# Attention heads transposed behind the key features instead of ahead of them

## What was changed

TensorE and ScalarE each get two calls in another order. The instructions and their waits stay the same.

```diff
 # TensorE, step p of a group
                             elif not last:
                                 v_half(p - GB, 0, xtn_hi, xtn_lo, use(g, first, last, f"v{p}"))
+                            if two:
+                                k_step((p + 2) % NP, u + 2, hi, lo)
                             if not (first and p < 2):
                                 ot_transposes((p - 2) % NP, u - 2, first and p == 2)
-                            if two:
-                                k_step((p + 2) % NP, u + 2, hi, lo)
 # ScalarE, step p of a group
                             v_turn(g, p, first, last)
+                            if two:
+                                exp_k_step(u + 2)
                             if not (first and p < 2):
                                 ot_hi_step(u - 2, first and p == 2)
-                            if two:
-                                exp_k_step(u + 2)
```

## The computation

```python
def _feature_map(x, proj):
    return jax.nn.elu(x @ proj) + 1.0
q, k, v = ((x @ W).reshape(B, S, 16, 64) for W in (Wq, Wk, Wv))
q, k = _feature_map(q, proj), _feature_map(k, proj)
# causal, per head: num = q . sum(k v^T), den = q . sum(k) + 1e-6
out = (num / den).reshape(B, S, 1024) @ Wo
```

## Baseline

| | |
|---|---|
| median of 3 runs | 1358.61 us (1357.73 to 1366.09) |
| profiled execution | 1358.54 us, span 1356.7 us |
| TensorE matmul busy | 1308.9 us (96%) |
| VectorE busy | 1046.3 us (77%) |
| ScalarE busy | 981.4 us (72%) |
| GpSimd busy | 464.1 us (34%) |
| TensorE busy tenths, 40 slices | `8999999999999999999869999999999999999995` |
| granted TensorE clock, tenths | `9999999999999999999989999999999999999997` |

### One profiled run, no edit

How to read it: one execution, slowest core, us unless ns; L and a number is a source line. 1 busy time by engine, 2 the same in 40 slices (tenths; PEclk the granted TensorE clock), 3 DMA queues, 4 the chain that set the end, 5 groups by cost and what they waited for, 6 DMA issues and landing times. The chain is left out here.

```text
span 1356.7 us, 50872 instructions
## 1 busy us (share of the span) xinstructions
PE 1308.9 (96%) x19853; PEld 1106.4 (82%) x19853; DVE 1046.3 (77%) x2486; ACT 981.4 (72%) x2066; POOL 464.1 (34%) x464
## 2 busy tenths in 40 slices
PE   8999999999999999999869999999999999999995
PEld 7788888888888888888658888888888888888884
DVE  5887777787777787777757878888887887888763
ACT  6877777777877777877547777777777767777762
POOL 2222222222222222222324354443435444444421
PEclk9999999999999999999989999999999999999997
DMA  9300000000000000000000000000000000000000
GB/s 239 90 3 1 0 0 0 0 0 0 0 0 0 0 0 0 0 0 0 2 4 8 7 13 14 13 13 11 7 13 13 14 13 13 8 11 13 13 16 16
DMA packets 43909, 19.24 MB, mean 14 GB/s; under 512 B 21915, under 2 KB 42331, under 8 KB 43867
## 3 DMA queue, kind: packets, MB, share of 16 engines
q1 hardware_dynamic: 43707, 18.61, 5.8%
q10 hardware_dynamic: 160, 0.03, 0.0%
HBM read 11.01 MB, written 4.19 MB: 11 GB/s over the span
## 5 line engine op out<-in xcount | busy, mean ns | idle before, releaser
L731 POOL TENSOR_TENSOR a_fq<-a_e_q,a_r_q 128x512 f32<-128x512 f32 x128 | 164.9, 1288 | 463.1 <-ACT a_e_q L607 463.1
L1025 POOL TENSOR_TENSOR b_pm<-b_e,b_rsum 128x1024 f32<-128x1024 f32 x64 | 122.5, 1914 | 363.0 <-DVE b_rsum L1461 363.0
L769 DVE TENSOR_TENSOR a_am<-PS,causal 128x512 f32<-128x512 f32 x256 | 164.4, 684 | 27.5 <-PE PS L423 27.5
L604 ACT ACTIVATE a_r_q<-PS 128x512 f32<-128x512 f32 x128 | 76.6, 599 | 144.9 <-PE PS L351 144.9
L787 DVE TENSOR_TENSOR a_ot_lo<-PS,a_ot_hi 128x512 fp32r<-128x512 f32 x128 | 88.5, 691 | 91.2 <-ACT a_ot_hi L626 91.1
L431 PEld LDWEIGHTS PS<-a_v,a_am 64*64 64x64 f32 x6144 | 118.9, 134 | 47.8 <-issue 47.8
L431 PE MATMUL PS<-a_v,a_am 64*64 64x65 f32 x6144 | 142.8, 222 | 6.3 <-DVE a_on L782 2.9
L1446 DVE TENSOR_TENSOR b_ot_lo<-PS,b_ot_hi 128x512 fp32r<-128x512 f32 x128 | 82.3, 685 | 59.8 <-ACT b_ot_hi L1278 58.0
L1278 ACT ACTIVATE b_ot_hi<-PS 128x512 fp32r<-128x512 f32 x128 | 69.7, 596 | 73.7 <-PE PS L1163 71.6
L1439 DVE TENSOR_TENSOR b_g_lo<-PS,b_g_hi 128x308 fp32r<-128x308 f32 x256 | 110.4, 472 | 16.0 <-ACT b_g_hi L1278 15.5
L423 PE MATMUL PS<-a_fq,a_fk 64*64 64x128 f32 (+1 forms) x4096 | 109.6, 244 | 0.4 <-issue 0.4
(11 more groups left out here) (215 smaller groups left out, 3782.1 us busy)
## 6 DMA issues: line engine op xcount, KB each, us to landing
b_v2l<-b_v_outer SPq DMA_DIRECT2D x512, 6.5 KB
CX<-in_ctx SPq DMA_DIRECT2D x1, 2464.0 KB
out_x<-X SPq DMA_DIRECT2D x16, 128.0 KB, 1.9
out_x<-X SPq DMA_DIRECT2D x32, 64.0 KB, 2.1
X<-in_x SPq DMA_DIRECT2D x2, 768.0 KB, 13.6
rawv<-in_L_attn_Wq SPq DMA_DIRECT2D x1, 512.0 KB, 4.1
rawo<-in_L_attn_Wk SPq DMA_DIRECT2D x1, 512.0 KB, 4.6
CX<-in_L_attn_Wv SPq DMA_DIRECT2D x1, 512.0 KB, 5.4
```

Source lines behind the costliest of these rows:

```text
L731: pool.tensor_tensor(fq[:, p % 2], e_q[:], r_q[:], ALU.add).then_inc(fq_done, 1)
L769: dve.tensor_tensor(am[:, p % 2, j].rearrange("k (c e) s -> k c e s", e=2), PS[:, B_A + j, :].rearrange("k (c e s) -> k c e s", e=2, s=S), ...
L1025: pool.tensor_tensor(pm[:, q % 2].rearrange("s p i b c -> s (p i) b c"), keys, factor.broadcast_to([128, 2 * QH, 2, KM]), ALU.mult).then_i ...
```

## Timing with the edit

Run time went up by 3.0%.

The changed kernel takes 1400.92 us (1400.08 to 1403.25, 6 runs) beside 1359.44 us of the kernel before (1357.73 to 1366.09, 6 runs): 1.0299 times as long, 95% interval 1.0275 to 1.0323. The profiled execution took 1400.93 us.

The account below looks back on a forecast made before the run. TensorE's step (about 4.95 us) was taken to hold the first stage, VectorE close behind. Losses of 2.8 us less 0.2 gave 2.6 a group; sixteen groups, 42 us, made 1358.6 into 1400; predicted 1398 us, range 1374 to 1416.

Parts of the forecast that it names:

- The copy was said to end about 1.0 us later: On ScalarE, the high copy falls behind two key passes, each beginning 0.48 us after the one before: about 1.0 us later.
- 0.45 us of slack: On VectorE, only 0.45 us lay between low part and masks in a plain step, so masks slip about 0.5 us.
- 1.0 (statistics): Loss in a group's step with statistics, where nothing lay between VectorE's low part and the masks: 1.0 us.
- 0.9 (normalising the input): Loss in a group's step that normalises the input, layer-norm work behind VectorE's low part: 0.9 us.
- 0.5 (residual): Loss in a group's step with the residual: 0.5 us.
- 0.4 us (plain steps): Loss counted for a plain step in a group of eight steps: 0.4 us.
- About every second step: First stage: TensorE's order one step earlier sets the copy's time, so a held-back step returns slack and every second pays.
- TensorE was to gain about 0.2 us: TensorE's transposes trade places with the key features, taking about 0.2 us off a group's loss of 2.8 us.
- The sum: Group of eight steps: 2.8 us lost, less 0.2 us gained, 2.6; sixteen groups make 42 us.
- The way to no change: Key's projection ends 0.35 us sooner, VectorE's idle time takes the remaining slip: some 1364 us; within 1% had chance 0.12.

## Looking back

### Why the prediction was right in the main, and where it was off

The main cause of the loss is the place of ScalarE's high copy of the transposed heads. Behind the key's two passes it ends 0.99 us later than before: from the start of the query's last projection matmul to the copy's end it was 3.16 us (404.23 to 407.39) and is 4.15 us (405.76 to 409.91). VectorE, which works in order, stands still for it, and behind its low part (the rest that the high copy leaves) stand the masks, whose end leads through the normalising to the next tiles of TensorE. With the copy moved alone, and the transposes left where they were, the kernel took 1423.13 us beside 1361.72; with the copy put between the two passes, and all else as changed, 1376.58 us; with nothing but VectorE's layer-norm work taken from behind the low part, 1380.9 us beside the 1400.92 of the change. None of these three moves an instruction of TensorE; they move the copy past passes of the key, or work from behind the low part, and the time follows. Putting the copy all the way back ahead of the key's passes, with the transposes left behind the key features, gains less, 1389.09 us. There the copy still ends 0.44 us late, as it waits for the later transposes, and the key's passes behind it hold up the next query's projection (about 19 us of waits, an estimate from 14.1 us in 94 of 128 steps); how these two share the loss, no run separates.

- The copy was said to end about 1.0 us later: measured 0.99 us. Right.
- A plain step was said to have 0.45 us of slack and one with statistics none, so that the losses fall on a few steps of a group: right in kind. Predicted were 1.0 (statistics), 0.9 (normalising the input), 0.5 (residual) and 0.4 us (plain steps); the tiles' intervals grew by 0.87, 0.65, 0.34 and, in the other five steps, 0.49 us. The first three were sized too large by 0.13 to 0.25 us.
- About every second step was said to pay, as a step held back gives the next its slack again: not so in the times. The three plain steps 5-6, 6-7 and 7-0 grew by 0.08, 0.17 and 0.17 us, 0.42 together where 0.4 was forecast for one of them. What alternates is the wait: the tiles start 0.33 us after the normalising ends in steps 5 and 7, about the shortest that the traces show, so they wait for it there, and 1.02 and 0.51 us after it in steps 4 and 6 (medians of 14 groups). From tiles over the copy and the masks to the tiles two steps on it took 10.16 us (5-6 and 6-7) and 10.26 us (6-7 and 7-0), where 9.91 and 9.92 had been enough.
- TensorE was to gain about 0.2 us in a group from its new order: this step failed. With the transposes gone from ahead of it, the key's first weight load waits 0.2 us for ScalarE's second pass over the query (19.3 us in 87 waits), a wait that did not exist before. With the copy between the key's two passes, early enough for the masks to start as before, a plain step took 5.00 us beside 4.95 or 4.96: a cost of 0.04 us, no gain.
- The sum: a group lost 2.35 us where 2.6 were forecast. Sixteen times that is 37.6 us; the first and last groups, which the sum took for ordinary ones, add 4.7 us. So the 42 us of the sum met the 42.3 us of the trace partly by luck, because two errors cancel.
- The way to no change was that the key's projection ends 0.35 us sooner and absorbs the slip. It did happen in part: the key's last projection matmul started 0.40 us sooner after the query's (2.14 us where it was 2.54). With the copy late but the key not earlier the kernel took 1423.13 us, with both 1400.92 us. It absorbed about a third of the loss and not the whole.

### What to carry to other kernels

When an instruction is moved behind others on one engine, look at the engine that waits for it, and at what stands behind the waiting instruction in that engine's order: the delay is paid by that work, even where its own inputs are there. Read the slack from the idle time ahead of that work in each kind of step, since a step with extra work may have none. If the late instruction has to stay late, independent work of the waiting engine can be put ahead of the wait.

### What the runs showed of the hardware that was not expected

Moving TensorE's transposes alone cost 27.4 us (1389.09 beside 1361.72), though TensorE and ScalarE did the same work. In a plain step the copy waited 0.34 us for the later transposes and held up the key's two passes behind it, and as query and key share a PSUM bank the next query's projection waited for them, up to 0.4 us at a time; the four of eight steps with this wait lost 1.21 of a group's 1.94 us. Two moves that each cost time by themselves, 27.4 and 61.4 us, cost 41.5 us together and not their sum.
